# Cross-attention with a mixture-of-experts layer: sorted expert tiles added to the output by indirect DMA instead of being gathered back

**Profiler page.** The page is one execution under the profiler, slowest core; times in us unless marked ns, Lnnn a source line. Parts: engine busy times, 40 slices in busy tenths (PEclk is TensorE's granted clock), DMA queues, the critical chain, the costliest instruction groups (busy, mean ns, idle before and its releaser), DMA issues.

```text
span 193.1 us, 4846 instructions
## 1 busy us (share of the span) xinstructions
PE 164.7 (85%) x1549; PEld 118.2 (61%) x1549; DVE 112.2 (58%) x429; ACT 83.5 (43%) x179; POOL 77.6 (40%) x117
## 2 busy tenths in 40 slices
PE   7889888999999999999999998999998899891000
PEld 2556665776866876876877675667886666670000
DVE  0394965357758757557557689554767754265131
ACT  2254356656646546556555666534223223220000
POOL 7446161400801841841802806434324100676470
PEclk9999999999999999999999999999999999997555
DMA  5999999999999970100100100136446458789554
GB/s 142 229 282 351 343 413 417 416 419 414 420 413 419 415 291 12 54 3 0 58 0 5 54 2 3 59 111 194 145 143 228 136 167 258 230 265 317 184 155 143
DMA packets 23846, 40.12 MB, mean 208 GB/s; under 512 B 3622, under 2 KB 16270, under 8 KB 23822
## 3 DMA queue, kind: packets, MB, share of 16 engines
q1 hardware_dynamic: 17120, 31.02, 44.4%
q10 hardware_dynamic: 5166, 4.60, 7.6%
q0 software_dynamic: 1536, 4.20, 6.9%
HBM read 12.81 MB, written 27.00 MB: 206 GB/s over the span
## 4 chain that ended last, share of the span: by engine, by line
PE 59%; DVE 13%; DMA 9%; POOL 6%; issue 5%; DVEq 3%; ACT 1%; POOLq 1%; SPq 1%; ACTq 0%
PE bank L995 8%; PE bank L955 8%; PE s_ps L905 7%; PE bank L925 7%; PE bank L886 5%; POOL xn L407 4%; DMA bk_sb<-in_L_xattn_bk_dram 4%; DMA xn<-sorted_y,back 3%; PE bank L982 3%; PE bank L964 3%; PE bank L1021 3%; DMA sorted_y<-ys 2%; DVE ys L744 2%; PE bank L1040 2%; DVEq L737 2%
## 5 line engine op out<-in xcount | busy, mean ns | idle before, releaser
L487 ACT ACTIVATE probs<-s_ps 77x512 f32<-77x512 f32 x64 | 32.7, 591 | 20.3 <-PE s_ps L909 20.3
L582 DVE TENSOR_REDUCE smax<-bank 128x4 f32<-128x308 f32 x64 | 26.2, 472 | 16.8 <-PE bank L886 16.6
L332 POOL TENSOR_TENSOR rstd<-mv,minus_half 128x2 f32<-128x2 f32 x8 | 5.7, 709 | 59.3 <-DVE mv L562 59.3
L407 POOL DMA_INDIRECT xn<-sorted_y,back x16 | 15.9, 991 | 21.7 <-DMA sorted_y<-ys 17.4
L905 PE MATMUL s_ps<-qT,kz 32*77 32x256 f32 x256 | 23.4, 389 | 0.6 <-ACT nmaxT L458 0.6
L495 ACT COPY xsT<-s_ps 128x256 f32<-128x256 f32 x30 | 11.1, 374 | 28.8 <-PE s_ps L1031 21.8
L1040 PE MATMUL bank<-we_sb,xsT 128*128 x76 | 20.9, 397 | 1.4 <-ACT xsT L495 1.3
L376 POOL DMA_INDIRECT sorted_x<-xn,row x16 | 16.2, 1014 | 9.2 <-DVE row L687 5.8
L925 PE MATMUL bank<-probs,vaug 77*32 77x256 f32 x256 | 17.3, 385 | 0.0
L955 PE MATMUL bank<-xnT,wq_sb 128*128 128x256 f32 x64 | 15.4, 384 | 1.7 <-DVE smax L582 0.8
L995 PE MATMUL bank<-wo_sb,attnT 128*128 128x256 f32 x64 | 15.8, 390 | 0.0
(11 more groups left out here) (128 smaller groups left out, 290.0 us busy)
## 6 DMA issues: line engine op xcount, KB each, us to landing
sorted_x<-zeros SPq DMA_DIRECT2D x18, 1024.0 KB, 17.7
xs<-sorted_x SPq DMA_DIRECT2D x30, 128.0 KB, 2.7
sorted_y<-ys ACTq DMA_DIRECT2D x30, 128.0 KB, 2.9
x_sb<-in_x_dram SPq DMA_DIRECT2D x8, 256.0 KB, 8.3
we_sb<-in_L_ffn_expert_w_dram SPq DMA_DIRECT2D x8, 256.0 KB, 6.6
out_dram<-x_sb SPq DMA_DIRECT2D x7, 256.0 KB, 2.3
be_sb<-in_L_ffn_expert_b_dram SPq DMA_DIRECT2D x8, 128.0 KB, 6.3
ctx_sb<-in_ctx_dram ACTq DMA_DIRECT2D x2, 231.0 KB
```

What stands on the lines that cost most here:

```text
L407: g.indirect_dma_start(xn2[:, b, t % T], None, sorted_y[n][:, :], bass.IndirectOffsetOnAxis(ap=back[:, t:t + 1].bitcast(U32), axis=0)).the ...
L487: a.activation(probs[:, n % U].rearrange("p r s -> p (r s)"), s_ps[r][0:SK, :], ACT.Exp).then_inc(S["exp"], 1)
L582: v.tensor_reduce(smax[:, i, 4 * r:4 * r + 4], bank_of["mx", b, k][:, 0:4 * SK].rearrange("p (h k) -> p h k", k=SK), AX_X, ALU.max).then_i ...
```

**Old kernel.**

- time, median of 3 runs: 194.74 us (194.6 to 195.23)
- the profiled execution: 194.8 us; its span in the profile 193.1 us
- PE busy: 164.7 us (85% of the span)
- DVE / ACT / POOL busy: 112.2 (58%) / 83.5 (43%) / 77.6 (40%) us
- share of the chain that ended last: PE 59%, DVE 13%, DMA 9%, POOL 6%, issue 5%
- GpSimd gathers `xn<-sorted_y`: 16, 991 ns each

**Computes.**

```python
x = x + xattn(layernorm(x), ctx, ...)        # 8 batches x 256 tokens x 256, 16 heads, 77 keys

def ffn(x, router_w, router_b, expert_w, expert_b):      # x: layernorm of the line above
    xt = x.reshape(2048, 256)
    probs = softmax(xt @ router_w + router_b)            # 8 experts
    gate, idx = max(probs), argmax(probs)                # one expert for each token
    e_out = (xt @ expert_w[idx]) + expert_b[idx]
    return gate[:, None] * e_out

x = x + ffn(layernorm(x), ...)               # the output, 8 x 256 x 256, f32
```

**Change tried.**

- A row of `sorted_x` grows from 256 to 258 floats: the normed token times its gate, the gate, and the token's number. ScalarE makes the scaled copy (`scale_rows`), and the gates are computed batch by batch ahead of the scatter, which waits for both. Filler rows carry a token number out of range.
- SyncE stores `x_sb`, which holds the residual, to the output before the tiles.
- `take_y` gives product + gate x bias, and GpSimd adds each tile's rows to the output rows that the tile's own token column names, by an indirect DMA with `compute_op=ALU.add` (`put`); rows out of range are dropped.
- `sorted_y`, the stores to it, the gathers, `way_back`, `combine` and the final stores of the output are gone. 30 adds take the place of 16 gathers.
- `xs` and `ys` become rings of 10 buffers instead of 6, and a buffer is free when its add has landed.

```diff
-    XRING, YRING = 6, 6
-    BEHIND = 6
+    RING = 10
+    GATE, TOKEN, ROW = DM, DM + 1, DM + 2
+    NOWHERE = 1 << 20
...
+    out_rows = out.rearrange("b s d -> (b s) d")
-    sorted_x = [nc.dram_tensor(f"sorted_x{g}", (NE * CAP[g] + NE * P, DM), F32, kind="Internal").ap()
+    sorted_x = [nc.dram_tensor(f"sorted_x{g}", (NE * CAP[g] + NE * P, ROW), F32, kind="Internal").ap()
                 for g in range(2)]
...
 @block.sync
+            def put_residual(b):
+                sp.wait_ge(S["x2"], b + 1)
+                sp.dma_start(out_v[b], x_sb[:, b]).then_inc(s_out[group_of[b]], 16)
+
+            for b in range(L):
+                put_residual(b)
             for g in range(2):
+                if g == 1:
+                    put_residual(L)
                 sp.wait_ge(s_tile_row[g], 2)
                 sp.wait_ge(s_scattered[g], 16 * GT[g])
                 for n in range(FIRST[g], FIRST[g] + SLOTS[g]):
                     first = nc.sync.value_load(tile_row[0:1, n:n + 1], min_val=0, max_val=NE * CAP[g] + (NE - 2) * P)
-                    if n >= XRING:
-                        sp.wait_ge(S["xsT"], n - XRING + 1)
-                    sp.dma_start(xs[n % XRING][:], sorted_x[g][bass.ds(first, P), :]).then_inc(s_xs[n % XRING], 16)
-            for t in range(NT):
...
+                    if n >= RING:
+                        sp.wait_ge(s_put[n % RING], 16 * (n // RING))
+                    sp.dma_start(xs[n % RING][:], sorted_x[g][bass.ds(first, P), :]).then_inc(s_xs[n % RING], 16)
+            for r in range(RING):
+                sp.wait_ge(s_put[r], 16 * len(range(r, ST, RING)))
...
 @block.gpsimd
             def scatter(b):
                 pool.wait_ge(S["row"], b + 1)
-                pool.wait_ge(S["xn2"], T * (b + 1))
+                pool.wait_ge(S["scaled"], T * (b + 1))
...
-                                         xn2[:, b, t % T], None).then_inc(s_scattered[group_of[b]], 16)
+                                         xrow[:, b, t % T], None).then_inc(s_scattered[group_of[b]], 16)
...
-            norm2(L)
-            scatter(E)
-            scatter(L)
-            for n in range(2):
-                pool.wait_ge(S["back"], n + 1)
...
-                        g.indirect_dma_start(xn2[:, b, t % T], None, sorted_y[n][:, :],
-                                             bass.IndirectOffsetOnAxis(ap=back[:, t:t + 1].bitcast(U32), axis=0)
-                                             ).then_inc(s_back[b], 16)
+            def put(n):
+                if n in FIRST:
+                    pool.wait_ge(s_out[FIRST.index(n)], 16 * len(GROUPS[FIRST.index(n)]))
+                pool.wait_ge(S["y_sb"], n + 1)
+                g.indirect_dma_start(out_rows[:, :],
+                                     bass.IndirectOffsetOnAxis(ap=xs[n % RING][:, TOKEN:TOKEN + 1].bitcast(U32), axis=0),
+                                     ys[n % RING][:], None, bounds_check=B * SQ - 1, oob_is_err=False,
+                                     compute_op=ALU.add).then_inc(s_put[n % RING], 16)
+            for kind, n, _ in TAIL:
+                if kind == "wo":
+                    norm2(n)
+                elif kind == "rank":
+                    scatter(n)
+                elif kind == "tile":
+                    put(n)
...
 @block.scalar
-            def put_y(n):
...
+            def exp_logits(b):
+                act.wait_ge(s_rt[b], 2)
+                a.activation(elg[:, T * b:T * b + T], lgm[:, T * b:T * b + T], ACT.Exp).then_inc(S["elg"], 1)
+            def scale_rows(b):
+                act.wait_ge(S["gate"], b + 1)
+                act.wait_ge(S["xn2"], T * (b + 1))
+                for i in range(T):
+                    a.mul(xrow[:, b, i, 0:DM], xn2[:, b, i], xrow[:, b, i, GATE:GATE + 1]).then_inc(S["scaled"], 1)
...
+                if valid(step + BACK - 1):
+                    scale_rows(step + BACK - 1)
...
 @block.vector
             def take_y(n, e):
-                if n >= YRING:
-                    dve.wait_ge(s_ys[n % YRING], 16 * (n // YRING))
+                if n >= RING:
+                    dve.wait_ge(s_put[n % RING], 16 * (n // RING))
                 dve.wait_ge(S["y"], n + 1)
-                v.tensor_tensor(ys[n % YRING][:].unsqueeze(1), bank_of["tile", n, 0][:, 0:DM].unsqueeze(1),
-                                be_sb[:, bass.ds(e, 1), :], ALU.add).then_inc(S["y_sb"], 1)
+                v.scalar_tensor_tensor(out=ys[n % RING][:].unsqueeze(1), in0=be_sb[:, bass.ds(e, 1), :],
+                                       scalar=xs[n % RING][:, GATE:GATE + 1],
+                                       in1=bank_of["tile", n, 0][:, 0:DM].unsqueeze(1),
+                                       op0=ALU.mult, op1=ALU.add).then_inc(S["y_sb"], 1)
...
                 if valid(k - 1):
+                    gates(k - 1)
                     rows(k - 1)
...
-            for t in range(SLOTS[1] - BEHIND, NT):
-                combine(t)
```

More of the change, by code:

```diff
@@ L54, in xattn_moe_kernel @@
     out_v = out.rearrange("b (p i) d -> b p i d", i=T)
-    sorted_x = [nc.dram_tensor(f"sorted_x{g}", (NE * CAP[g] + NE * P, DM), F32, kind="Internal").ap()
+    out_rows = out.rearrange("b s d -> (b s) d")
+    sorted_x = [nc.dram_tensor(f"sorted_x{g}", (NE * CAP[g] + NE * P, ROW), F32, kind="Internal").ap()
                 for g in range(2)]
-    sorted_y = [nc.dram_tensor(f"sorted_y{g}", (SLOTS[g] * P, DM), F32, kind="Internal").ap() for g in range(2)]
     with ExitStack() as ctx:
@@ L128, in xattn_moe_kernel @@
         xn2 = sb("xn2", [P, B, T, DM])
+        xrow = sb("xrow", [P, B, T, ROW])
+        gate_sum = sb("gate_sum", [P, NT])
         xn2T = sb("xn2T", [P, C, 2, SQ])
@@ L135, in xattn_moe_kernel @@
         cand = sb("cand", [P, NT, NE])
-        gate = sb("gate", [P, NT])
         ohg = sb("ohg", [P, NT, NE])
@@ L154, in xattn_moe_kernel @@
         tile_row = sb("tile_row", [1, ST], I32)
[L155 to L162, removed]
+        zeros = sb("zeros", [P, ZT, ROW])
+        xs = [sb(f"xs{n}", [P, ROW]) for n in range(RING)]
+        ys = [sb(f"ys{n}", [P, DM]) for n in range(RING)]
         xsT = [sb(f"xsT{n}", [P, DM]) for n in range(2)]
-        names = ("idle zeroed ident masks parity slots pick vaug_set wq wk wv bk bq bv wo bo router we be bqs bkp bvb "
+        names = ("idle cleared zeroed ident masks parity slots pick vaug_set wq wk wv bk bq bv wo bo router we be bqs bkp bvb "
                  "ctxT ctxT_sb kT kz_act kz_dve xT xT_sb q q_sb "
@@ L168, in xattn_moe_kernel @@
                  "scores exp pv pv_sb oT rec onorm aT aT_sb wo_ps x2 bn2 ag2 var2 rstd2 xn2 x2T x2T_sb "
-                 "lg_ps lg oh out "
-                 "sort_c oh_z zeros rank row_e filled row st back_st back xsT xsT_sb y y_sb comb").split()
+                 "lg_ps lg oh token elg sum gate scaled "
+                 "sort_c oh_z zeros rank row_e filled row st xsT xsT_sb y y_sb").split()
         S = {n: sem("s_" + n) for n in names}
         s_ctx = [sem(f"s_ctx{i}") for i in range(2)]
-        s_xs = [sem(f"s_xs{i}") for i in range(XRING)]
-        s_ys = [sem(f"s_ys{i}") for i in range(YRING)]
-        s_back = [sem(f"s_back{b}") for b in range(B)]
+        s_xs = [sem(f"s_xs{i}") for i in range(RING)]
+        s_put = [sem(f"s_put{i}") for i in range(RING)]
+        s_out = [sem(f"s_out{g}") for g in range(2)]
         s_rt = [sem(f"s_rt{b}") for b in range(B)]
-        s_gate = [sem(f"s_gate{g}") for g in range(2)]
-        s_elg = [sem(f"s_elg{g}") for g in range(2)]
         s_zfill = [sem(f"s_zfill{g}") for g in range(2)]
@@ L276, in _ @@
                     sp.dma_start(sorted_x[g][n * FT * P:(n + 1) * FT * P].rearrange("(p a t) d -> p a t d", p=P, t=ZT),
-                                 zeros[:].unsqueeze(1).broadcast_to([P, FT // ZT, ZT, DM])).then_inc(s_zfill[g], 16)
+                                 zeros[:].unsqueeze(1).broadcast_to([P, FT // ZT, ZT, ROW])).then_inc(s_zfill[g], 16)
+            def put_residual(b):
[3 more added lines that the diff above has]
+                put_residual(b)
             for g in range(2):
+                if g == 1:
+                    put_residual(L)
                 sp.wait_ge(s_tile_row[g], 2)
@@ L349, in _ @@
                    allow_small_or_imprecise_dtypes=True).then_inc(S["ident"], 1)
+            g.iota(xrow[:, :, :, TOKEN].bitcast(I32), pattern=[[SQ, B], [1, T]], base=0,
+                   channel_multiplier=T).then_inc(S["token"], 1)
             g.memset(before_me[:], 1.0).then_inc(S["sort_c"], 1)
@@ L371, in scatter @@
                 pool.wait_ge(S["row"], b + 1)
-                pool.wait_ge(S["xn2"], T * (b + 1))
+                pool.wait_ge(S["scaled"], T * (b + 1))
+                if b == 0:
+                    pool.wait_ge(S["token"], 1)
                 if b == GROUPS[group_of[b]][0]:
@@ L495, in take_xsT @@
                 a.copy(xsT[n % 2][:], s_ps[n % 2][:, 0:DM]).then_inc(S["xsT_sb"], 1)
[L497 to L502, removed]
-            def put_y(n):
```

(48 more changed lines are left out.)

**After the run.** Slower: a run takes 7.2% more time than it did.

The kernel became slower: 208.88 us (median of 4 runs, 208.62 to 209.45) against 194.67 us for the kernel before, a ratio of 1.072 (95% interval 1.067 to 1.076). The profiled execution took 208.85 us, its span is 207.1 us.

A forecast was written before the change was run, and what follows sets the result against it. TensorE bounds to about 175 us, then GpSimd's adds: last add at 177.5 us, 5 us landing, 0.5 us wait, span 183 us; with 1.5 us stalls, smaller pieces and 1.7 us beyond the span, 186.5 us, range 182 to 195.

The forecast's parts named there:

- the way back goes, and its tail of 18 us with it: Behind TensorE's end at about 175 us, the last tiles' stores, gathers, combinations and output stores, 18 us, are removed.
- an adding indirect DMA holds GpSimd as long as a gather, 1.25 us a period: On GpSimd in the tail, each add was priced like the earlier indirect DMAs, whose starts are 1.25 us apart.
- the 5 us it was given: Landing of the last add: at least the scatter's 2.5 us, estimated at 5 us because an add also reads the output.
- the adds keep pace with the tiles: In the tail, tile results and GpSimd's adds both come 1.25 us apart, though GpSimd can't make up a delay.
- the add of tile 9 starts at about 152.5 us: Last scatters, running to 150.5 us, also wait about 1.5 us for gate and scaled copy, so add 9 starts about 152.5 us.
- ScalarE's 1 us more in each step is mostly hidden: In each of the six or seven steps ScalarE takes 1 us more, most of it hidden.
- the ring costs 1.5 us: In the tile loop a buffer is held about 12 of the 12.5 us that ten tiles last; stalls put at 1.5 us.
- the prediction's way to the slower side: DRAM adds land in 8 us or more, so the ring paces tiles at 1.8 us, ending near 199 us; slower: chance 0.15.
- predicted at about 177.5 us: Start of add 29 on GpSimd, 20 periods after add 9 at about 152.5 us.

**Why the prediction was wrong.**

The prediction said 186.5 us (182 to 195), faster; the kernel took 208.9 us, 14.2 us more than the kernel before it.

**The main cause** is the time for which one adding indirect DMA holds GpSimd: 1.55 us, with 0.30 us ahead of each, where a plain indirect DMA of the same 128 rows takes 0.98 us and the same gap. The thirty adds are in one engine's order, the last 27 of them, with four scatters among them, follow each other without a pause, and that sets the end. With plain writes in place of the adds, all else equal (the output then lacks the residual), the stretch from the fourth put to the end of the last shrank from 55.2 to 40.4 us and the kernel took 194.0 instead of 208.9 us.

Point by point:

- **That the way back goes, and its tail of 18 us with it: right.** The gathers, the combinations and the last stores are gone. With plain writes and the late start mended the kernel took 188.5 us, 0.972 of the time before, though with an output that lacks the residual.
- **That an adding indirect DMA holds GpSimd as long as a gather, 1.25 us a period: this step failed.** The 1.25 us were read from gathers, and the scatters are alike; an add was neither, and its period was 1.86 us. Against the 1.29 us of plain writes at the same place that is 27 x 0.57 = 15 us over the unbroken chain, which outweighs what the way back gave. The prediction did price the reading of the output that an add needs, but into the landing, which is paid once at the end, instead of into the engine's hold, which is paid 27 times. The landing came out at 3.8 us in the median, under the 5 us it was given.
- **That the adds keep pace with the tiles fell with it.** Tile 9's result stood ready 7 us before its add, tile 29's 9 us. The late tile results of the profile after are partly an effect: buffers come free at GpSimd's pace. (The results of before were also read one tile off; they came 1.33 us apart, not 1.25, which made no difference here.)
- **That the add of tile 9 starts at about 152.5 us: it started at 164.2 us.** Three parts, by the start of tile 9's indirect DMA in three kernels: with plain writes 161.0 us, so 3.2 us are the holds of the adds ahead of it; with plain writes and the start mended 154.5 us, so 6.5 us are a late start; 2.0 us are left, in which GpSimd has scatters and plain writes back to back from the fourth write on, which the sum did not count.
- **That ScalarE's 1 us more in each step is mostly hidden: wrong, and this is part of the second cause, the late start.** ScalarE waited 6.5 us in all for gates that VectorE computed behind the residual sum, and TensorE then for the copies behind that wait; the second norms on GpSimd came 14.9 us apart in the middle of the pipeline instead of 14.3. Together with a residual store that stood ahead of the tile loads in SyncE's order this put off the fourth add by 6.7 us. The store moved alone gave 1.3 us (207.6 us), the store and an earlier gate together 6.4 us (202.5 us): with the store moved, TensorE waited 2.2 us for ScalarE's late copy of the first tile where it had waited 3.6 us for the tile's load, so one delay had hidden behind the other.
- **That the ring costs 1.5 us: it cost nothing here, where GpSimd set the pace.** With 14 buffers instead of 10 the kernel took 209.3 us. So the prediction's way to the slower side, slow landings that make the ring of ten the pace at 1.8 us a tile, named nearly the right pace for the wrong reason: the adds came 1.86 us apart, but by GpSimd's hold.

The account closes on the start of the last tile's indirect DMA: predicted at about 177.5 us, it was at 201.5 us with the change, at 187.5 us with plain writes, and at 180.3 us with plain writes and the start mended (there in the fastest execution, 187.0 us). So of 24.0 us the adds' hold made 14.0, the late start 7.2 (6.7 us where it was mended with the adds in place), and the scatters and periods that were counted too short 2.8. The 1.5 us that the ring was to cost and did not bring the 24.0 us down to the 22.4 us by which the forecast missed (208.9 against 186.5 us). That the kernel with both causes taken away comes within 2 us of the forecast is in part luck: the 1.5 us of stalls that did not come cover half of the 2.8 us that were counted too short.

Why the hold is longer is not shown by a run, but two counts speak. GpSimd's DMA queue had 1536 packets for 32 plain indirect DMAs before the change, 48 each; after it 5088, which with 16 scatters of 48 leaves 144 for each add; with plain writes 2208, again 48 each. And the hold did not change when all 128 rows of each tile were added instead of those in range (1562 ns in the mean both times), nor did the 144 packets. So in these runs the longer hold comes with three times as many packets and does not follow the bytes. The profile shows no bytes for the reading of the output: HBM read is 10.74 MB with adds and with plain writes. The Trainium skill, "DMA: Bandwidth & Descriptors", section "SWDGE vs HWDGE vs iDMA", says that DMAs of GpSimd have their descriptors computed by software on that engine and that accumulation is possible only there; a hold that is longer where there are more packets, and the same for more bytes, agrees with it, but no run here shows what GpSimd does inside the instruction.

**What to carry to other kernels.**

Take the price of an operation on an in-order engine from rows of that very operation: an indirect DMA that adds held GpSimd 1.55 us where one that writes or gathers held it 0.98 to 1.01 us in the mean, and thirty of them made the kernel 14.9 us slower than thirty plain ones. Where an engine shows only its issue gaps between instructions up to the end, look at it first as the bound, even if the chain of waits runs through DMA landings; enlarging the buffers that the chain points to changes one number and tells the two apart: here 14 buffers instead of 10 gave 209.3 against 208.9 us. A producer that newly gates a copy in another engine's order (here gate, then scaled copy, then everything behind it) belongs where its input is ready, not where it is convenient.

**What was not expected of the hardware.**

- An adding indirect DMA of 128 rows of 1 KB makes 144 packets and holds GpSimd 1.55 us; a plain one 48 packets and 0.98 us.
- Rows that the bounds check drops save nothing on the issuing engine: the hold was 1562 ns with 30 x 128 rows in range and with 2048 of 3840. They save bytes (4.23 against 6.05 MB on the queue); the landing was 3.8 against 4.0 us in the median, with the rows in another table.
